# Wider loads of q and k and another order of copies in a two-layer graph attention

## The diff under test

Each head's operands come in four transfers of 256 KB (64 partitions) and not in eight of 128 KB. ScalarE runs one exponential ahead of the copies and not two, and issues the exponential before both copies of a tile. ScalarE copies the low halves of tiles 0, 1, 2, 4, 5, 6 of each chunk and the high halves of 1, 2, 5, 6; VectorE copies the other two low and four high halves, so that it has both halves of tiles 3 and 7. VectorE inverts the sums at the chunk's tile 2 and not 3, and inverts and divides ahead of its copies of that step; the last inversion falls inside the loop.

```diff
-INVERT_AT = 3
+INVERT_AT = 2
 DIVIDE_AT = 2
 TRAIL = 3
-SCALAR_LOWS = (0, 1, 4, 5)
-SCALAR_HIGHS = (1, 2, 3, 5, 6, 7)
-LEAD = 2
+SCALAR_LOWS = (0, 1, 2, 4, 5, 6)
+SCALAR_HIGHS = (1, 2, 5, 6)
+LEAD = 1
...
-        QK_IN = 16 * 8
+        QK_IN = 16 * 4
...
                 heads = slice(j * HD, (j + 1) * HD)
-                for row, part in enumerate((0, 0, 1, 1)):
-                    sp.dma_start(q_st[row * HD:(row + 1) * HD, j].bitcast(F32), scratch.q[r, part, heads, :]).then_inc(qk_loaded[j], 16)
-                for row, part in enumerate((0, 1, 0, 1)):
-                    sp.dma_start(k_st[row * HD:(row + 1) * HD, j].bitcast(F32), scratch.k[r, part, heads, :]).then_inc(qk_loaded[j], 16)
+                for i in range(2):
+                    sp.dma_start(q_st[i * 2 * HD:(i + 1) * 2 * HD, j].bitcast(F32),
+                                 scratch.q[r, i, heads, :].unsqueeze(0).broadcast_to([2, HD, N])).then_inc(qk_loaded[j], 16)
+                for i in range(2):
+                    sp.dma_start(k_st[i * 2 * HD:(i + 1) * 2 * HD, j].bitcast(F32), scratch.k[r, :, heads, :]).then_inc(qk_loaded[j], 16)
...
             for n in range(LAST):
-                copy_half(n, 0)
                 if n + LEAD < LAST:
                     exp(n + LEAD)
+                copy_half(n, 0)
                 copy_half(n, 1)
...
                 if x < LAST:
                     negate(x)
-                if x >= TRAIL:
-                    copy_half(x - TRAIL, 0)
-                    copy_half(x - TRAIL, 1)
+
                 cc = x // CT
                 if x % CT == INVERT_AT and cc:
                     invert(cc - 1)
                 if x % CT == DIVIDE_AT and 2 <= cc < LAST_CHUNK:
                     divide(cc - 2)
+                if x >= TRAIL:
+                    copy_half(x - TRAIL, 0)
+                    copy_half(x - TRAIL, 1)
...
             divide(LAST_CHUNK - 2)
-            invert(LAST_CHUNK - 1)
             divide(LAST_CHUNK - 1)
```

## The program it belongs to

```python
def layer0(h, adj):                     # h = relu(layernorm(x)), x = x + layer0(h, adj)
    q, k, v = heads(h @ Wq + bq), heads(h @ Wk + bk), heads(h @ Wv + bv)
    scores = q @ k.T / sqrt(32) + beta * adj
    scores = where(adj > 0, scores, -9e15)
    return merge(softmax(scores) @ v)

def layer1(h, adj):                     # the same residual around it
    q, k, v = heads(h @ Wq.T), heads(h @ Wk.T), heads(h @ Wv.T + bv)
    a = q @ k.T * 384 ** -0.5 + adj     # rows that are all zero are treated apart
    return merge(softmax(a) @ v) @ Wo.T + bo
```

## The kernel as it stood

| what | value |
|---|---|
| time, median of 3 (lowest, highest) | 3894.56 us (3893.32, 3899.7) |
| profiled execution's own time | 3901.47 us |
| its span | 3899.9 us |
| TensorE matmuls busy | 3689.2 us (95%) |
| VectorE busy | 3175.2 us (81%) |
| ScalarE busy | 2963.7 us (76%) |
| hardware DMA queue, share of 16 engines | 42.3% |
| 2400 to 2800 us (attend, second layer): TensorE, VectorE, ScalarE busy | 395.34, 360.04, 373.77 us |
| bias and maximum (VectorE, L635), mean of one | 1212 ns, 1536 times |
| granted TensorE clock, mean | 0.98 |

### One profiled run, no edit

One profiled execution on the slowest core, in us unless ns is written; L12 is line 12 of the kernel. 1 busy time (PEld: TensorE's weight loads), 2 busy tenths in 40 slices (PEclk: granted clock), 3 DMA queues, 4 the chain that ended last, 5 costly groups with the idle time before them and its releaser, 6 DMA issues. The chain is left out here.

```text
span 3899.9 us, 89071 instructions
## 1 busy us (share of the span) xinstructions
PE 3689.2 (95%) x31752; PEld 2896.6 (74%) x31752; DVE 3175.2 (81%) x5938; ACT 2963.7 (76%) x5392; POOL 713.7 (18%) x291
## 2 busy tenths in 40 slices
PE   7997799999999999999699979999999999999968
PEld 6886577777777777777588867777777777777758
DVE  5665699999989989989566669989989999999955
ACT  3323699999999999999222259999999999999941
POOL 0000671634434251610000000000000000000025
PEclk9998899999999999999799989999999999999989
DMA  5566334434535244442577755344344444352438
GB/s 193 225 238 218 121 107 138 111 117 110 147 85 155 82 145 107 124 111 68 193 284 277 279 172 145 104 127 117 121 141 112 121 110 137 95 154 75 109 118 291
DMA packets 261912, 573.74 MB, mean 147 GB/s; under 512 B 58961, under 2 KB 140785, under 8 KB 261521
## 3 DMA queue, kind: packets, MB, share of 16 engines
q1 hardware_dynamic: 248354, 513.52, 42.3%
q0 software_dynamic: 13168, 55.05, 4.3%
HBM read 391.40 MB, written 176.96 MB: 146 GB/s over the span
## 5 line engine op out<-in xcount | busy, mean ns | idle before, releaser
L635 DVE CUSTOM_DVE_ANT_0 rows_attend<-s_ps_attend,bias_attend 128x1024 f32<-128x1024 f32 x1536 | 1834.1, 1212 | 76.8 <-POOL bias_attend L571 26.3
L595 ACT ACTIVATE rows_attend<-rows_attend,neg_max_attend 128x1024 f32<-128x1024 f32 x1536 | 1781.2, 1160 | 34.2 <-DVE neg_max_attend L635 34.2
L720 PEld LDWEIGHTS t_ps_attend<-ident_attend,rows_attend 128*128 128x128 f32 x12288 | 1409.5, 141 | 334.8 <-issue 98.1
L720 PE MATMUL t_ps_attend<-ident_attend,rows_attend 128*128 128x128 f32 x12288 | 1620.8, 275 | 17.6 <-DVE probs_attend L479 16.4
L479 ACT COPY probs_attend<-t_ps_attend 128x512 f32<-128x512 f32 x1920 | 1117.6, 582 | 189.2 <-PE t_ps_attend L720 174.0
L707 PE MATMUL s_ps_attend<-k_st_attend,q_st_attend 128*128 128x512 f32 x3072 | 1098.9, 439 | 76.3 <-DMA k_st_attend<-k_parts 65.5
L479 DVE COPY probs_attend<-t_ps_attend 128x512 f32<-128x512 f32 x1152 | 792.0, 688 | 243.2 <-PE t_ps_attend L720 243.2
L734 PE MATMUL o_ps_attend<-probs_attend,v_attend 128*32 128x256 f32 x12288 | 743.7, 383 | 1.8 <-DVE out_t_attend L649 1.8
L734 PEld LDWEIGHTS o_ps_attend<-probs_attend,v_attend 128*32 128x32 f32 x12288 | 361.4, 110 | 337.4 <-issue 140.5
L707 PEld LDWEIGHTS s_ps_attend<-k_st_attend,q_st_attend 128*128 128x128 f32 x3072 | 466.4, 192 | 117.6 <-DMA k_st_attend<-k_parts 80.7
L362 PE MATMUL unit_ps_project<-h_t_project,w_parts_project 128*128 128x512 f32 x1728 | 423.8, 400 | 0.0
(11 more groups left out here) (46 smaller groups left out, 1364.7 us busy)
## 6 DMA issues: line engine op xcount, KB each, us to landing
q_st_attend<-q_parts SPq DMA_DIRECT2D x768, 128.0 KB, 2.7
k_st_attend<-k_parts SPq DMA_DIRECT2D x768, 128.0 KB, 3.1
bias_attend<-in_adj SPq DMA_DIRECT2D x128, 512.0 KB, 7.4
q_parts<-parts_project SPq DMA_DIRECT2D x48, 1024.0 KB, 3.9
k_parts<-parts_project SPq DMA_DIRECT2D x48, 1024.0 KB, 3.9
x_project<-in_x POOLq DMA_DIRECT2D x18, 1536.0 KB, 7.5
v_rows<-v_out_project SPq DMA_DIRECT2D x32, 768.0 KB, 4.3
v_attend<-v_rows SPq DMA_DIRECT2D x48, 512.0 KB, 3.4
```

The source lines that it names most:

```text
L595: nc.scalar.activation(rows[:, n % 4], rows[:, n % 4], ACT.Exp, bias=neg_max[:, n // TILES % 2, t:t + 1], scale=-1.0, accum_out=row_sums[: ...
L635: nc.vector.tensor_tensor_reduce(out=rows[:, n % 4], in0=s_ps[:, n % 2], in1=bias[:, b % 2, q], scale=-1.0, scalar=BIG, op0=ALU.add, op1=A ...
L720: last = nc.tensor.transpose(t_ps[:, (2 * n + half) % T_BANKS, k * P:(k + 1) * P], rows[:, n % 4, half * HALF + k * P:half * HALF + (k + 1 ...
```

## Timing with the edit

Run time went up by 78.9%.

The changed kernel takes 6969.77 us (median of 4, 6965.27 to 6974.76) against 3896.71 us for the kernel before in the same comparison (median of 4): ratio 1.7887, 95% interval [1.7856, 1.7918]. The forecast was 3855 us, range 3822 to 3895.

A forecast was written before the change was run, and what follows sets the result against it. The prediction took TensorE to set the pace inside attend (busy 395.3 of 400 us). It summed 3894.6 - 41 (wait on k) - 3 (layer starts) + 5 (new order) to about 3855 us, range 3822 to 3895.

The forecast's parts named there:

- half the loads take half the issue time, so that the wait on k goes: Last chunk of a group: issuing 16 loads takes SyncE 7.3 + 4 = 11 us, which fits about 15 us.
- A larger load that lands later: Loads of q and k: a transfer twice as large landing later would add to the slower case; no size given.
- the way to slower: In attend, TensorE waits for rows or a bank each half chunk, 384 times 0.2 us, 77 us: 3930 us; slower 0.13.
- fewer loads bring 41 us, and 3 more at the starts of the layers: TensorE's 65.5 us wait on k in attend loses 41 us; shorter issue at two layer starts saves some 3 us.
- the new order costs about 5 us: Attend's new order of exponentials and copies should neither cost nor bring much; 5 us of loss taken.
- the three engines' work does not change and ScalarE keeps its lead: In attend, ScalarE still copies ten halves a chunk, VectorE six; exponential first leaves ScalarE the same lead at low copies.

## Looking back

### Why the prediction was wrong

**The main cause: the loads of q and k kept only about two of the sixteen DMA engines busy (13.0%, 2.1 engines).** The source of every new load has an outermost dimension of length 2 (two copies for q, two parts for k). While they ran, the queue moved 50 GB/s; at that rate the 4.2 MB of a group take some 84 us (an estimate), where the kernel has about 60 us a group and can start them only in the last quarter. With the new loads alone put into the kernel before it took 6956.69 us (one run); with four loads of the same size a head, but 32 rows outermost in the source, the changed kernel took 3892.71 us instead of 6969.77. There the queue's share was 88.9% while they ran. Only the outermost lengths 2 and 32 were run: what other lengths give was not shown.

- **That half the loads take half the issue time, so that the wait on k goes: the step that failed.** The prediction priced a load by what SyncE pays to issue it, 0.45 us, and put nothing in its sum for the transfer itself, as if twice the bytes would land about as before. The landing of before (2.7 and 3.1 us for 128 KB) belonged to a shape with 32 rows outermost. With the new shape issuing two loads took up to 12.45 us in the stretch that was read. The wait of TensorE on k went from 65.5 to 1987.8 us, not to 24, and 714 us of waiting (16.4 before) stood behind VectorE, which waited for a divisor that landed late (up to 13.6 us after its issue, 3.7 before). Even with 32 rows outermost the issue time was too low: a load of 256 KB took about 0.6 us to issue, so 16 take about 9.6 us and not 7.3.
- **A larger load that lands later was named as an addition to the way to slower, without a size.** It was nearly the whole of it, 3060.6 of 3073.1 us, and by the engines at work (2.1 of sixteen) and not by size: loads of the same 256 KB with 32 rows outermost landed in 4.1 and 4.9 us. The price given, 3930 us, came from TensorE waiting 0.2 us in each half chunk for bursts of copies; such gaps cost 0.09 us a chunk, some 17 us in all.
- **The clock was left out.** TensorE now stands idle for up to 30.8 us at a time; its granted clock is 0.781 over the span, against 0.98, and the same 31752 matmuls are busy for 444 us more. Waits of 2620 us and these 444 us are 3064 of the 3073 us between the profiled executions.
- **That fewer loads bring 41 us, and 3 more at the starts of the layers: right in kind, too large.** With four loads of 32 rows outermost and the old order of copies the kernel took 3871.4 us against 3896.15, 25 us less (ratio 0.9935, interval [0.9918, 0.9951]). The wait fell from 65.5 to 31.3 us: the first loads of the two layers keep 30 us, not 24.
- **That the new order costs about 5 us: right that it is small, off in size.** Alone it gave 3899.1 us, ratio 1.0004 [0.9993, 1.0015], as it cut the wait on k to 32.3 us while each chunk without loads grew from 14.94 to 15.03 us. With that wait gone in either order the cost is open to see: with loads of 32 rows outermost the new order took 3892.71 us and the old one 3871.4, 21 us less. So two gains that the prediction added up are in part the same one: under the new order fewer loads bring 6 us and not 25.
- **That the three engines' work does not change and ScalarE keeps its lead: held for the work alone.** The counts are the same, and copies and exponentials last as before (582 and 590 ns for ScalarE's copy). But with the new order alone TensorE's waits on negated rows went from 8.1 to 26.7 us and its busy time from 3689.2 to 3709.5 us, neither of which the prediction has.

### What to carry to other kernels

Before merging transfers, look at the outermost dimension of the merged one. Here a source dimension of length 2 outermost had 13.0% of sixteen engines and 50 GB/s (2505 to 2550 us) and the kernel took 6969.77 us; the same bytes with 32 outermost had 88.9% of them (1472 to 1492 us) and the kernel took 3892.71 us. If the consumer allows any order of the stacked rows, as long as both operands have the same, as the sum over them does here, they can be interleaved rather than stacked: that alone makes the difference of 3077 us between the two kernels. And check the DMA share in the profile where a load is the last to arrive. Here TensorE's waits on k of up to 30.8 us stood beside a share of 0.13, near 2/16, while the queue moved 513.43 MB in all against 513.52 before: fewer engines were busy, and the bytes were not more.

### What the runs showed of the hardware that was not expected

- The counts of packets fit one small packet for each engine that takes part in a load: 16 fewer for each load saved where 32 rows are outermost (12288 / 768), and, with two engines a load, 23040 fewer in the changed kernel and 11520 fewer with k alone in pairs, to the packet. So in these four kernels two pages side by side agree with the number of engines that the shares show (13.0% and 12.9% of sixteen, 2.1 engines, where the length is 2); the small packet itself is inferred.
- Issues took longer while such loads held the queue at 13.0% of sixteen engines: two took up to 12.45 us (changed kernel, 2505 to 2600 us), against 1.18 to 1.94 us for two of 256 KB with 32 rows outermost (1471 to 1490 us), and four small stores of inverse sums behind them took 6.50 us against 1.29 to 1.70 before. What holds the issue up was not tried.
- One issue of 256 KB with 32 rows outermost took about 0.6 us (1.18 for two of q) against 0.45 us for one of 128 KB, so halving the number of loads took a third off the issue time and not a half. They landed in 4.1 and 4.9 us against 2.7 and 3.1.
- In the changed kernel, in a stretch with TensorE busy 39.75 of 94.20 us, its granted clock was 0.67, and 1.00 in the next 40 us, busy throughout. A pair of score matmuls took 1.22 us after 11.08 us of idle time, at a granted clock of 0.50; the pair ahead of that idle time took 0.71 us at 1.00.

The window view of the changed kernel for that, four stretches (length; busy us and instructions of TensorE, its weight loads, VectorE, ScalarE, GpSimd; granted clock, DMA share, GB/s), and the two pairs:

```profile
2505.80:2600.00 94.20, 39.75 (x282) 28.10 (x281) 26.86 (x50) 27.76 (x51) 18.50 (x7) 0.67 0.13 51
2600.00:2640.00 40.00, 40.00 (x382) 30.47 (x384) 36.97 (x68) 37.88 (x71) 29.22 (x9) 1.00 0.11 34
2517.40:2518.20 0.80, 0.80 (x8) 0.67 (x7) 0.80 (x2) 0.80 (x2) 0.00 (x0) 1.00 0.12 51
2530.00:2531.30 1.30, 1.22 (x3) 0.92 (x4) 0.00 (x0) 0.00 (x0) 0.00 (x0) 0.50 0.12 50
```

```profile
2517.42 0.71 PE L709 MATMUL s_ps_attend<-k_st_attend,q_st_attend 128*128 128x512 f32 x2
...
2530.08 1.22 PE L709 MATMUL s_ps_attend<-k_st_attend,q_st_attend 128*128 128x512 f32 x2 [11.08 <-DMA k_st_attend<-k_parts]
```
